# The second product of two feed-forward networks as one plain fp32 matmul in place of three fp32r matmuls

### Which function is being tuned?

```python
def _ffn(x, w1, b1, w2, b2):
    h = jax.nn.gelu(x @ w1.T + b1)
    return h @ w2.T + b2            # the product that the change touches

# first layer, x is (8, 512, 128)
h = _layernorm(x) * (1 + ca) + sa
x = x + ga * _L0_attn_ref(h)        # softmax over cosine similarities
h = _layernorm(x) * (1 + cb) + sb
shared_out = _ffn(xf, shared_w1, shared_b1, shared_w2, shared_b2)      # all 4096 tokens
for e in range(8):                                                     # top 2 of 8 experts
    acc += comb[:, e] * _ffn(xf, spec_w1[e], spec_b1[e], spec_w2[e], spec_b2[e])
x = x + gb * (shared_out + acc)
# second layer: 16-head causal attention, then a gated recurrence over 8 steps
```

### What was edited?

The second product of each chunk, of the shared FFN and of the experts, becomes one plain fp32 matmul of the loaded second weights and the gelu output. The high and low halves of the gelu output and of the second weights are no longer made, so the casts and subtractions of the weights have 512 columns in place of 1024. Of the gelu output eight chunks (first phase) or four (second phase) are held; of the loaded weights four pages in place of two, and the biases are read where they were loaded. The first product stays in three fp32r matmuls. The stage orders lose the removed stages and are otherwise the same.

```diff
@@ -195,7 +189,7 @@
 
 
 
-XR, WG, WR, BR = 3, 2, 2, 3
+XR, WG, WR = 3, 4, 2
 
 
 def load_page(sp, dram, w, t):
@@ -210,15 +204,23 @@
 
 def high_weights(dve, w, t):
     dve.wait_ge(w["wg_in"][t % WG], 16 * (t // WG + 1))
-    dve.tensor_copy(w["wh"][:, t % WR, :, :, :].rearrange("p a c d -> p (a c d)"), w["wg"][:, t % WG, 0:2 * FF]).then_inc(w["whi"], 1)
+    dve.tensor_copy(w["wh"][:, t % WR, :, :].rearrange("p c d -> p (c d)"), w["wg"][:, t % WG, 0:FF]).then_inc(w["whi"], 1)
 
 
 def low_weights(eng, w, t):
     eng.wait_ge(w["whi"], t + 1)
-    eng.tensor_copy(w["bias"][:, t % BR, :], w["wg"][:, t % WG, 2 * FF:2 * FF + NC + 1])
-    eng.tensor_tensor(w["wl"][:, t % WR, :, :, :].rearrange("p a c d -> p (a c d)"), w["wg"][:, t % WG, 0:2 * FF],
-                       w["wh"][:, t % WR, :, :, :].rearrange("p a c d -> p (a c d)").bitcast(F32),
-                       ALU.subtract).then_inc(w["wlo"], 1)
+    eng.tensor_tensor(w["wl"][:, t % WR, :, :].rearrange("p c d -> p (c d)"), w["wg"][:, t % WG, 0:FF],
+                      w["wh"][:, t % WR, :, :].rearrange("p c d -> p (c d)").bitcast(F32), ALU.subtract).then_inc(w["wlo"], 1)
+
+
+def second_weights(w, t, c):
+
+    return w["wg"][:, t % WG, FF + c * P:FF + (c + 1) * P]
+
+
+def page_bias(w, t, c):
+
+    return w["wg"][:, t % WG, 2 * FF + c:2 * FF + c + 1]
 
 
 def first_block(nc, ins, keep, dram):
@@ -275,8 +277,7 @@
         older, taken, owns = sb("older", [P, NR]), sb("taken", [P, NR]), sb("owns", [P, NTILE, NR])
         in_old, owner, owner_new = sb("in_old", [P, NT, NR]), sb("owner", [P, NTILE]), sb("owner_new", [P, NTILE])
 
-        g = sb("g", [P, NC, S])
-        gh, gl = sb("gh", [P, NC, S], F32R), sb("gl", [P, NC, S], F32R)
+        g = sb("g", [P, 2 * NC, S])
         yT = sb("yT", [P, S])
 
         PS = ctx.enter_context(nc.psum_tensor("PA", [P, 8, 512], F32))
@@ -387,10 +384,6 @@
                 modulate.wait()
                 pool.tensor_tensor(h, h, row[1], ALU.add).then_inc(s["h2tok"], 1)
 
-            def low_part(b, c):
-                pool.wait_ge(s["gh"], NC * b + c + 1)
-                pool.tensor_tensor(gl[:, c, :], g[:, c, :], gh[:, c, :].bitcast(F32), ALU.subtract).then_inc(s["gl_pool"], 1)
-
             def scatter(b, k):
                 pool.wait_ge(s["pos"], b + 1)
                 pool.wait_ge(s["h2tok"], b + 1)
@@ -484,16 +475,9 @@
 
             def gelu(b, c):
                 act.wait_ge(s["mm1"], NC * b + c + 1)
-                if b:
-
-                    act.wait_ge(*low_ready(b - 1, c))
-                act.activation(g[:, c, :], g_bank(NC * b + c), ACT.Gelu_apprx_tanh, bias=b1[:, c:c + 1]).then_inc(s["g"], 1)
-
-            def high_part(b, c):
-                act.wait_ge(s["g"], NC * b + c + 1)
-                if b:
-                    act.wait_ge(s["mm2"], NC * (b - 1) + c + 1)
-                act.copy(gh[:, c, :], g[:, c, :]).then_inc(s["gh"], 1)
+                if b >= 2:
+                    act.wait_ge(s["mm2"], NC * (b - 2) + c + 1)
+                act.activation(g[:, NC * (b % 2) + c, :], g_bank(NC * b + c), ACT.Gelu_apprx_tanh, bias=b1[:, c:c + 1]).then_inc(s["g"], 1)
 
             def router_tanh(b):
                 act.wait_ge(s["top"], b + 1)
@@ -611,17 +594,16 @@
                 if n >= 2:
                     pe.wait_ge(s["g"], n - 1)
                 hi, lo = h2h[:, b % HB, :], h2l[:, b % HB, :]
-                pe.matmul(g_bank(n), wh[:, 0, c, :], hi, start=True, stop=False)
-                pe.matmul(g_bank(n), wh[:, 0, c, :], lo, start=False, stop=False)
-                pe.matmul(g_bank(n), wl[:, 0, c, :], hi, start=False, stop=True).then_inc(s["mm1"], 1)
+                pe.matmul(g_bank(n), wh[:, c, :], hi, start=True, stop=False)
+                pe.matmul(g_bank(n), wh[:, c, :], lo, start=False, stop=False)
+                pe.matmul(g_bank(n), wl[:, c, :], hi, start=False, stop=True).then_inc(s["mm1"], 1)
 
             def second_product(b, c):
                 if b:
                     pe.wait_ge(s["x2"], b)
-                pe.wait_ge(*low_ready(b, c))
-                pe.matmul(YB, wh[:, 1, c, :], gh[:, c, :], start=(c == 0), stop=False)
-                pe.matmul(YB, wh[:, 1, c, :], gl[:, c, :], start=False, stop=False)
-                pe.matmul(YB, wl[:, 1, c, :], gh[:, c, :], start=False, stop=(c == NC - 1)).then_inc(s["mm2"], 1)
+                pe.wait_ge(s["g"], NC * b + c + 1)
+                pe.matmul(YB, wsh[:, FF + c * P:FF + (c + 1) * P], g[:, NC * (b % 2) + c, :], start=(c == 0),
+                          stop=(c == NC - 1)).then_inc(s["mm2"], 1)
 
             def transpose_z(b):
                 pe.wait_ge(s["yT"], b + 1)
@@ -904,10 +886,6 @@
                     st.wait()
                     dve.tensor_scalar(w["rows"][:, 0:WG], owner[:, 0:WG], tab("row"), None, ALU.add).then_inc(s["owners"], 1)
 
-            def low_part(b, c):
-                dve.wait_ge(s["gh"], NC * b + c + 1)
-                dve.tensor_tensor(gl[:, c, :], g[:, c, :], gh[:, c, :].bitcast(F32), ALU.subtract).then_inc(s["gl_dve"], 1)
-
             def finish(b):
                 dve.wait_ge(s["z_ps"], b + 1)
                 dve.wait_ge(s["x1"], b + 1)
@@ -936,9 +912,9 @@
             for n in range(5):
                 stages[f"pages{n}"] = lambda b, n=n: take_pages(b, n)
             pipeline(stages, FIRST_ORDER["dve"])
-            for t in range(WG):
+            for t in range(WR):
                 high_weights(dve, w, t)
-            for t in range(WG):
+            for t in range(WR):
                 low_weights(dve, w, t)
             st.wait()
             dve.tensor_scalar(w["rows"][:, WG:NTILE], owner[:, WG:NTILE], tab("row"), None, ALU.add)
@@ -1071,12 +1046,11 @@
 
             def next_weights(t):
 
-                pool.wait_ge(w["wlo"], t - WG + 1)
+                pool.wait_ge(s["yT"], t - WG + 1)
                 load_weights(pool, ins, w, t)
 
             def split_low(t):
-                if t >= BR:
-                    pool.wait_ge(s["yT"], t - BR + 1)
+                pool.wait_ge(s["mm1"], NC * (t - WR + 1))
                 low_weights(pool, w, t)
 
             def gather(b, k):
@@ -1108,7 +1082,7 @@
             pool.wait_ge(s["const"], 1)
             stages = {"gather0": lambda b: gather(b, 0), "gather1": lambda b: gather(b, 1), "thirdrstd": third_rstd,
                       "fourthrstd": fourth_rstd}
-            page_stages(lambda t: split_low(t) if t >= WG else None, "low_weights", stages)
+            page_stages(lambda t: split_low(t) if t >= WR else None, "low_weights", stages)
             page_stages(lambda t: next_weights(t) if t >= WG else None, "load_weights", stages)
             pipeline(stages, SECOND_ORDER["pool"], count)
 
@@ -1123,22 +1097,15 @@
             def gelu(i):
                 t, c = divmod(i, NC)
                 act.wait_ge(s["mm1"], i + 1)
-                if i >= GR:
-                    act.wait_ge(s["gl"], i - GR + 1)
-                act.activation(g[:, i % GR, :], g_bank(i), ACT.Gelu_apprx_tanh,
-                               bias=bias[:, t % BR, c:c + 1]).then_inc(s["g"], 1)
-
-            def high_part(i):
-                act.wait_ge(s["g"], i + 1)
                 if i >= RING:
                     act.wait_ge(s["mm2"], i - RING + 1)
-                act.copy(gh[:, i % RING, :], g[:, i % GR, :]).then_inc(s["gh"], 1)
+                act.activation(g[:, i % RING, :], g_bank(i), ACT.Gelu_apprx_tanh, bias=page_bias(w, t, c)).then_inc(s["g"], 1)
 
             def result(t):
                 act.wait_ge(s["mm2"], NC * (t + 1))
                 if t >= 2:
                     act.wait_ge(s["y_ps"], t - 1)
-                act.activation(yT[:, t % 2, :], Y, ACT.Identity, bias=bias[:, t % BR, NC:NC + 1]).then_inc(s["yT"], 1)
+                act.activation(yT[:, t % 2, :], Y, ACT.Identity, bias=page_bias(w, t, NC)).then_inc(s["yT"], 1)
 
             def modulate(b):
                 act.wait_ge(s["h3_ps"], b + 1)
@@ -1232,19 +1198,17 @@
                 if i >= 2:
                     pe.wait_ge(s["g"], i - 1)
                 a = t % WR
-                pe.matmul(g_bank(i), wh[:, a, 0, c, :], xh[:, t % 2, :], start=True, stop=False)
-                pe.matmul(g_bank(i), wh[:, a, 0, c, :], xl[:, t % 2, :], start=False, stop=False)
-                pe.matmul(g_bank(i), wl[:, a, 0, c, :], xh[:, t % 2, :], start=False, stop=True).then_inc(s["mm1"], 1)
+                pe.matmul(g_bank(i), wh[:, a, c, :], xh[:, t % 2, :], start=True, stop=False)
+                pe.matmul(g_bank(i), wh[:, a, c, :], xl[:, t % 2, :], start=False, stop=False)
+                pe.matmul(g_bank(i), wl[:, a, c, :], xh[:, t % 2, :], start=False, stop=True).then_inc(s["mm1"], 1)
 
             def second_product(i):
                 t, c = divmod(i, NC)
-                pe.wait_ge(s["gl"], i + 1)
+                pe.wait_ge(s["g"], i + 1)
                 if c == 0 and t:
                     pe.wait_ge(s["yT"], t)
-                a = t % WR
```

(53 more changed lines are left out.)

### What did one profiled run look like?

One profiled execution on the slowest core, in us unless ns is written; L12 is line 12 of the kernel. 1 busy time (PEld: TensorE's weight loads), 2 busy tenths in 40 slices (PEclk: granted clock), 3 DMA queues, 4 the chain that ended last, 5 costly groups with the idle time before them and its releaser, 6 DMA issues. The chain is left out here.

```text
span 618.5 us, 8871 instructions; the slowest of 8 cores (598.9 to 618.5 us)
## 1 busy us (share of the span) xinstructions
PE 510.7 (83%) x2580; PEld 382.2 (62%) x2580; DVE 446.2 (72%) x1171; ACT 350.5 (57%) x759; POOL 309.1 (50%) x317
## 2 busy tenths in 40 slices
PE   4498869799877853988999977889997989899976
PEld 2244546566655642767777755668775767678855
DVE  2889898899998744577777788688866667675542
ACT  1375766658553420777788766779773344355511
POOL 0444477859775544255545888874625164210000
PEclk9999797789887776799999998999989789899977
DMA  7799100000000122654555453532101010000000
GB/s 177 145 281 247 25 19 17 31 17 23 34 29 23 35 90 81 144 153 140 152 144 161 131 162 120 132 95 65 42 27 48 4 35 23 14 2 2 1 0 18
DMA packets 27215, 47.82 MB, mean 77 GB/s; under 512 B 4624, under 2 KB 12696, under 8 KB 27168
## 3 DMA queue, kind: packets, MB, share of 16 engines
q1 hardware_dynamic: 19760, 26.71, 16.3%
q0 software_dynamic: 7408, 20.55, 11.7%
HBM read 30.70 MB, written 16.54 MB: 76 GB/s over the span
## 5 line engine op out<-in xcount | busy, mean ns | idle before, releaser
L1091 POOL DMA_INDIRECT yg<-y_d,ROWI x64 | 68.6, 1071 | 44.5 <-PE PC L1253 29.4
L1409 DVE TENSOR_TENSOR gl<-g,gh 128x512 fp32r<-128x512 f32 x92 | 73.4, 813 | 14.5 <-ACT gh L1135 12.2
L400 POOL DMA_INDIRECT pair_d<-a_h_tok,ROWI x64 | 64.8, 1012 | 27.1 <-issue 14.6
L1128 ACT ACTIVATE g<-PC,bias 128x512 f32<-128x512 f32 x92 | 61.9, 690 | 13.8 <-PE PC L1237 11.7
L1135 ACT CAST gh<-g 128x512 fp32r<-128x512 f32 x92 | 54.3, 622 | 0.0
L1335 PE MATMUL PC<-v,PT 128*128 128x128 f32 (+1 forms) x320 | 51.9, 300 | 0.0
L1245 PE MATMUL PC<-gh,wh 128*128 128x512 f32 x92 | 41.7, 453 | 10.7 <-DVE gl L1409 10.5
L219 POOL TENSOR_TENSOR wl<-wg,wh 128x1024 fp32r<-128x1024 f32 x21 | 49.9, 2377 | 0.0
L192 POOL TENSOR_TENSOR rstd<-mv,eps 128x4 f32<-128x4 f32 (+1 forms) x16 | 4.0, 252 | 90.3 <-DVE mv L181 90.3
L1335 PEld LDWEIGHTS PC<-v,PT 128*128 128x128 f32 (+1 forms) x320 | 44.4, 201 | 5.8 <-issue 0.7
L1170 ACT ACTIVATE E<-PC,nm 128x512 f32<-128x512 f32 (+3 forms) x64 | 31.6, 499 | 28.3 <-DVE nm L1464 18.8
(11 more groups left out here) (242 smaller groups left out, 1384.9 us busy)
## 6 DMA issues: line engine op xcount, KB each, us to landing
xg<-pair_d SPq DMA_DIRECT2D x23, 256.0 KB
y_d<-ytok SPq DMA_DIRECT2D x23, 256.0 KB
pair_d<-a_zeros SPq DMA_DIRECT2D x3, 1536.0 KB, 17.3
X<-in_x SPq DMA_DIRECT2D x8, 256.0 KB, 8.4
a_BC<-mod_d SPq DMA_DIRECT2D x8, 192.0 KB, 8.4
pair_d<-a_zeros SPq DMA_DIRECT2D x1, 1280.0 KB, 22.8
a_BC<-mod_d SPq DMA_DIRECT2D x8, 128.0 KB, 6.0
LATE<-mod_d SPq DMA_DIRECT2D x8, 128.0 KB, 11.9
```

The source lines that it names most:

```text
L400: pool.indirect_dma_start(pair_d, bass.IndirectOffsetOnAxis(ap=ROWI[:, b, k, t:t + 1], axis=0), h2_tok[:, b % 3, t, :], None).then_inc(s[f ...
L1091: pool.indirect_dma_start(yg[:, b % 2, k, t, :], None, dram["y"][0:done * B], bass.IndirectOffsetOnAxis(ap=ROWI[:, b, k, t:t + 1], axis=0) ...
L1128: act.activation(g[:, i % GR, :], g_bank(i), ACT.Gelu_apprx_tanh, bias=bias[:, t % BR, c:c + 1]).then_inc(s["g"], 1)
L1409: dve.tensor_tensor(gl[:, i % RING, :], g[:, i % GR, :], gh[:, i % RING, :].bitcast(F32), ALU.subtract).then_inc(s["gl"], 1)
```

### How long did it take before?

| What | Value |
|---|---|
| time, median of 3 runs | 623.13 us (620.24 to 626.7) |
| profiled execution, its time as the span of the slowest core | 618.5 us |
| spans of the 8 cores | 598.9 to 618.5 us |
| PE busy / PE weight load busy | 510.7 us (83%) / 382.2 us |
| DVE busy | 446.2 us (72%) |
| ACT busy | 350.5 us (57%) |
| POOL busy | 309.1 us (50%) |
| from 100 to 150 us: PE, DVE, ACT, POOL busy | 45.83, 46.02, 34.44, 37.78 us |
| from 150 to 200 us: the same | 40.42, 45.93, 25.57, 35.39 us |
| from 250 to 300 us: the same | 46.16, 34.76, 39.56, 23.07 us |
| from 300 to 350 us: the same | 46.32, 36.95, 41.54, 28.60 us |
| from 350 to 400 us: the same | 38.62, 41.41, 32.03, 42.82 us |

### What was expected?

TensorE was taken to set the pace in the pages and VectorE in the first phase. The terms, 3 us more in the pages and 8 us less in the first phase, sum to -5 us: 618 us, range 606 to 632.

### Did it help?

Change in run time: -3.3%.

| | before | after |
|---|---|---|
| median of 6 runs | 621.68 us | 599.74 us |
| ratio of the two, 95% interval | | 0.967 (0.956 to 0.978) |
| spans of the 8 cores, profiled execution | 598.9 to 618.5 us | 564.3 to 598.2 us |
| PE / DVE / ACT / POOL busy, slowest core | 510.7 / 446.2 / 350.5 / 309.1 us | 516.1 / 340.5 / 289.8 / 251.4 us |

The change took 22 us off the slowest core. A run in which one die has a lower granted clock is longer (one of the changed kernel's six took 626.35 us that way), so a median that holds such runs is given with its range. On the slowest core TensorE is busy 5 us longer than before, VectorE 106 us less, ScalarE 61 us less, GpSimd 58 us less.

What follows compares the result with a forecast made beforehand.

Steps and rivals of the forecast that it cites:

- the work taken from ScalarE and GpSimd is off the path: Whole kernel: removing casts and subtractions from these two helper engines was claimed to gain nothing; no time was counted.
- VectorE's own 16 subtractions: First phase, blocks 4 to 7: 16 subtractions of 0.68 us leave the busy VectorE, 11 us, of which 8 counted.
- TensorE's 5 us in the first phase: First phase: 32 x 0.17 = 5 us of additional matmul time, claimed to fit into waits TensorE has there.
- The pages: Stretch of the 23 pages: 20 us added on TensorE less 17 us of waits returned, so 3 us longer.
- A plain fp32 matmul at 0.86 us against 0.69 us for three fp32r ones: Second products in the pages: 0.17 us more for each of 92 chunks, 16 us in all.
- The other 4 us: Pages: first fp32r matmul behind a plain one takes 0.31 us, not 0.23; two more such turns a page.
- TensorE's added time arrives in whole: Pages: TensorE, busy 46 of 50 us in most of that stretch, was charged all 20 us of added time.
- The waits given back: Pages: 10.5 us for gelu's low halves and much of 9.5 us before the first product; 17 us counted.
- The mechanism there: Pages: much of the 9.5 us wait before the first product goes, with weight-split work halved and loads four pages ahead.
- From the last page to the last sum for the second attention: Tail of the second attention, after the pages: claimed not to change.

### Why was the prediction wrong?

The forecast was 618 us (606 to 632), from +3 us in the pages and -8 us in the first phase. Measured was 599.74 us, 22 us less than before (ratio 0.967, 0.956 to 0.978). The direction was right, the size a quarter.

**The main cause of the gain** is in the first phase and away from the changed matmul: GpSimd no longer does 16 subtractions of 512 columns in blocks 0 to 3. With these alone put back into the changed kernel, on data and into a tile that nobody needs, it took 617.4 us (613.2 to 624.9) instead of 599.7, and the first attention ended 17 us later. The 17.6 us are not a share of the 22 alone: the helpers' removed work gave back about 30 us, and the slower matmul took 6 to 9 of them.

**The step that failed** was the sentence that the work taken from ScalarE and GpSimd is off the path, a term put at nothing. GpSimd was busy 35 to 38 of 50 us between 100 and 200 us, and that share says nothing on what it does to its neighbour. While GpSimd subtracts, small instructions of VectorE stand: a cast of 128x8 took 1.29 us and an operation on 128x1 took 1.25 us, exactly beside two subtractions of 1.26 us, where without them they take 0.17 and 0.15 us. VectorE was the busiest engine of the phase, and the held time was inside its busy time. The trace before had the sign: 1.27 us for a GpSimd subtraction, and a median of 467 ns, up to 1805 ns, for a 128x32 addition on VectorE whose shortest was 183 ns. From 40 us to the end of the first attention VectorE was busy 120.7 of 133.1 us in the changed kernel and 136.3 of 150.1 us with the subtractions put back, on 450 and 451 instructions: its waits grew by 1.4 us and its busy time by 15.6. With fills of 1.11 us, which only write, in place of the subtractions about half of the loss, 8 us, stayed; there four casts of 128x8, held for 1.9 to 2.2 us instead of 0.17, make 7.7 us. So the loss is VectorE held up, in part while GpSimd reads beside its two-input instructions and in part while its casts wait for GpSimd's whole instruction. TensorE's granted clock fell with it, from 0.93 to 0.86 in that stretch, and no run separates the two; but a slower TensorE would show in VectorE's waits, which hardly grew.

The Trainium skill, "SBUF — State Buffer", section "Who interferes with whom", states that a VectorE instruction with two SBUF inputs contends with a GpSimd instruction that reads SBUF, and not with one that only writes it. This case agrees on the two-input addition: 760 ns median beside subtractions, 188 ns beside fills, 185 ns with neither. The same section has casts among the instructions that can contend with GpSimd; the cast of the row numbers was held for 2.16 us by two fills, which agrees.

**VectorE's own 16 subtractions** in blocks 4 to 7 of the first phase, forecast at 8 of their 11 us: with them put back the kernel took 605.3 us (601.6 to 610.1) and the pages began 4.8 us later. The mechanism was right, the size somewhat high. TensorE's 5 us in the first phase fit into its waits, as forecast: with only the matmul swapped in the kernel before, the pages began no later (241.9 against 243.7 us).

**The pages**, forecast 3 us longer from 20 us of TensorE less 17 us of waits, became 13.8 us shorter on the four cores that finish first and 8.2 us shorter on the slowest core. Each step of it:
- A plain fp32 matmul at 0.86 us against 0.69 us for three fp32r ones was right, to the hundredth. Two pages held TensorE 12.8 us before (14.54 us less waits of 1.7) and 14.17 us after: 1.4 us more, as counted.
- The other 4 us, for slower turns from plain to fp32r matmuls, were not there. The 0.31 us counted for such a turn was read from an fp32r matmul that follows plain matmuls of 128 columns (135.09 to 135.40 us in the kernel before). Behind the plain matmul of 512 columns the fp32r one took 0.23 us: one plain and one fp32r take 1.09 us, three plain and one fp32r 2.81.
- That TensorE's added time arrives in whole was wrong. With the matmul swapped and all else kept, the page stretch grew by 9 us where 16 were added, and the kernel took 632.7 us against 624.0 (6 to 7 us more by its two shortest runs); the rest filled waits.
- The waits given back were mis-sized most. They came to 13.8 + 16 = 30 us, not 17, on the four cores that finish first. The rows of waits had 20 us; where the other 10 lay was not divided further. From the store of the 12th page to that of the 20th, where the gathers for the second attention run beside the pages, the kernel gained 11.2 us (82.5 and 71.3 us). The mechanism there was as forecast: TensorE's first product waited for GpSimd's weight subtraction of 2.35 us behind gathers. With the weights' cast and subtraction alone put back to 1024 columns, the page stretch grew by 6.5 us; with the gelu cast and subtraction alone, by 7.0 us (3.1 and 2.3 us on the four later cores).

From the last page to the last sum for the second attention the time stayed as it was, as forecast (154.1 and 153.7 us).

### What carries over to other kernels?

Before an engine's work is called off the path, look at the longest instances of the small instructions on the engine beside it. Where a 128x8 operation takes 0.17 us at best and 1.3 us at times, find what ran on GpSimd in just that time: its removal can be worth more than its place on the path shows. When work is moved from three helpers to a full TensorE, price TensorE's extra time and the helpers' work separately; here the first cost 6 to 9 us by itself (632.7 against 624.0 us as medians), and the second gave back about 30 us (those and the 22 gained).

### What did the runs show of the hardware that was not expected?

- A VectorE instruction on one element a partition can take as long as a GpSimd instruction beside it (1.25 us instead of 0.15), and it counts as busy.
- A GpSimd fill, which reads nothing, held a VectorE cast of 8 elements for the length of two fills (2.16 us), but left two-input instructions alone (a multiplication of 128x512 took 0.68 us inside a fill of 1.14 us).
- An fp32r matmul of 512 columns took 0.31 us from its start to the next one's behind plain matmuls of 128 columns, and 0.23 us behind one of 512.
- The gain differs by die: 35 us on the cores that finish first (601.1 to 566.5 us, medians of four), 20 us on the slowest core of the same profiled executions (618.5 to 598.2 us). In the changed kernel the later die began its pages 8 us after the other; before the change the difference was 3 us. What causes this is open.
